# A summed term by term in the start-up of a fused graph block, with weights loaded in halves and wide matmuls on ones during the loads

## What was changed

- Weights are loaded in two halves each, not four quarters; `adj` is loaded ahead of the value weights, and the bias and the two scalars last, by SyncE, not by GpSimd.
- TensorE runs five 512-wide matmuls on ones while the loads run.
- L is turned in a row, into the banks where G was turned. A is summed term by term: `form_rows(kind, t)` adds one of the four terms to all block rows. G is turned between L's terms.
- `a_g_low` is waited for after two of the first pair's projections, not ahead of them; the scalars, the splits of the value weights and the squares of `adj` move to other places on ScalarE and VectorE.

```diff
@@ sync
-            for j in range(DC):
-                e = slice(j * P, (j + 1) * P)
-                sp.dma_start(raw[L][:, :, e], by_rows(w_lang_t)[:, :, e]).then_inc(S[f"ld_l_{j}"], 16)
-            for j in range(DC):
-                e = slice(j * P, (j + 1) * P)
-                sp.dma_start(raw[G][:, :, e], by_rows(w_grav_t)[:, :, e]).then_inc(S[f"ld_g_{j}"], 16)
+            for kind, w in ((L, w_lang_t), (G, w_grav_t)):
+                for half in range(2):
+                    e = slice(half * N, (half + 1) * N)
+                    sp.dma_start(raw[kind][:, :, e], by_rows(w)[:, :, e]).then_inc(S[f"ld_{KIND[kind]}_{half}"], 16)
             for c in range(C):
                 load(0, 0, c)
+            sp.dma_start(adj_raw[:], by_rows(adj)).then_inc(S["ld_adj"], 16)
             sp.dma_start(raw_v[:], by_rows(w_v)).then_inc(S["ld_wv"], 16)
             sp.dma_start(raw_o[:], by_rows(w_o_t)).then_inc(S["ld_wo"], 16)
-            sp.dma_start(adj_raw[:], by_rows(adj)).then_inc(S["ld_adj"], 16)
+            sp.dma_start(bias_b[:], bias.unsqueeze(0).broadcast_to([P, D])).then_inc(S["ld_bias"], 16)
+            sp.dma_start(scal[:, GATE:GATE + 1], gate_logit.to_broadcast([P, 1])).then_inc(S["ld_small"], 16)
+            sp.dma_start(scal[:, LSIG:LSIG + 1], log_sigma.to_broadcast([P, 1])).then_inc(S["ld_small"], 16)
@@ tensor
+            def turn_weights(kind, j):
+                pe.wait_ge(S[f"ld_{KIND[kind]}_{j // 2}"], 16)
+                if kind == G:
+                    pe.wait_ge(S["wn_l_lo"], j + 1)
+                for c in range(DC):
+                    mm = pe.transpose(turned_bank[j][:, c * P:(c + 1) * P], raw[kind][:, c, j * P:(j + 1) * P], ident[:])
+                mm.then_inc(S["mm_wt_" + KIND[kind]], 1)
+
+            def form_rows(kind, t):
+                pe.wait_ge(S[f"wn_{KIND[kind]}_lo"], t + 1)
+                passes = ((0, 0), (0, 1), (1, 0))
                 for i in range(DC):
-                    if kind == G:
+                    if kind == G and t == 0:
                         pe.wait_ge(S["a_l_lo"], i + 1)
-                    product(GRAMS[i][:, i * P:D], lambda a, t: wn[kind][a][:, t, i * P:(i + 1) * P],
-                            lambda a, t: wn[kind][a][:, t, i * P:D], DC, "mm_a_" + KIND[kind])
+                    for a, b in passes:
+                        mm = pe.matmul(GRAMS[i][:, i * P:D], wn[kind][a][:, t, i * P:(i + 1) * P], wn[kind][b][:, t, i * P:D],
+                                       start=(t == 0 and (a, b) == passes[0]), stop=(t == DC - 1 and (a, b) == passes[-1]))
+                    if t == DC - 1:
+                        mm.then_inc(S["mm_a_" + KIND[kind]], 1)
...
-            turn_weights(L)
-            turn_weights(G)
-            form_rows(L)
-            form_rows(G)
+            pe.wait_ge(S["c_ones"], 3)
+            for _ in range(WARM):
+                pe.matmul(turned_bank[3], ones_r[:], ones_r[:, 0:1].to_broadcast([P, D]), start=True, stop=True)
+            for j in range(DC):
+                turn_weights(L, j)
+            form_rows(L, 0)
+            form_rows(L, 1)
+            turn_weights(G, 0)
+            turn_weights(G, 1)
+            form_rows(L, 2)
+            turn_weights(G, 2)
+            turn_weights(G, 3)
+            form_rows(L, 3)
+            form_rows(G, 0)
+            form_rows(G, 1)
             form_low(L)
+            form_rows(G, 2)
+            form_rows(G, 3)
...
-            pe.wait_ge(S["a_g_low"], DC - 1)
             one_pair(0, 0, first=True)
@@ tensor, first pair
-                project_y(p, L)
+                    project_y(p, L, (0, 1))
+                    pe.wait_ge(S["a_g_low"], DC - 1)
+                    project_y(p, L, (2, 3))
@@ scalar
-            form_hi(G, (0, 1))
             normalise_h(0, 0)
-            form_hi(G, (2, 3))
+            raw_hi(wv_s, raw_v, "ld_wv", "c_wv_hi", (0, 1))
             form_low(L)
+            raw_hi(wv_s, raw_v, "ld_wv", "c_wv_hi", (2, 3))
+            form_hi(G, range(DC))
             halve(0, "mm_t", lambda j: GRAMS[j])
             form_low(G)
@@ vector
             turned_weights_lo(L)
-            turned_weights_lo(G)
+            turned_weights_lo(G, (0, 1))
             load_statistics(0, 0, range(C))
             mean_variance(0, st0, mv0, "stat0", "var0")
+            turned_weights_lo(G, (2, 3))
             shift(0, mv0, rs0, nm0, "rstd0", "norm0")
-            form_lo(L)
-            form_lo(G)
-            twice_rest(0, lambda j: GRAMS[j])
+            form_lo(L, range(DC))
+            form_twice(L)
+            square_adj()
+            raw_lo(wv_s, raw_v, "c_wv_hi", "c_wv_lo")
+            form_lo(G, range(DC))
+            twice_rest(0, lambda j: GRAMS[j], (0, 1))
...
```

More of the change, by code:

```diff
@@ L116, in adjacency_block @@
         wv_s, wo_s = v, h1s
-        names = """wait_carrier ld_x_0 ld_x_1 ld_x_2 ld_x_3 x_moved ld_adj ld_small ld_l_0 ld_l_1 ld_l_2 ld_l_3
-            ld_g_0 ld_g_1 ld_g_2 ld_g_3 ld_wv ld_wo st_out_0 st_out_1 st_out_2 st_out_3
+        names = """wait_carrier ld_x_0 ld_x_1 ld_x_2 ld_x_3 x_moved ld_adj ld_small ld_l_0 ld_l_1
+            ld_g_0 ld_g_1 ld_bias ld_wv ld_wo st_out_0 st_out_1 st_out_2 st_out_3
             c_inexact mm_inexact c_ident c_ones c_mask c_adj2 c_exp c_col
@@ L162, in adjacency_block @@
         GRAMS = [flat(gram[b][k]) for b in range(GP) for k in range(NC)]
-        turned_bank = [GRAMS, [ring[0][:], ring[1][:], ring[2][:], flat(rows)]]
+        turned_bank = [ring[0][:], ring[1][:], ring[2][:], flat(rows)]
         low_banks = [(ring[0][:], ring[1][:]), (ring[2][:], flat(rows))]
@@ L170, in low_place @@
             return low_banks[kind][1][:, (j - 1) * P:(2 * j - 1) * P]
+        WARM = 5
         LAST = PAIRS - 1
@@ L207, in _ @@
             by_rows = lambda w: w.rearrange("(c r) e -> r c e", r=P)
-            for j in range(DC):
-                e = slice(j * P, (j + 1) * P)
-                sp.dma_start(raw[L][:, :, e], by_rows(w_lang_t)[:, :, e]).then_inc(S[f"ld_l_{j}"], 16)
-            for j in range(DC):
-                e = slice(j * P, (j + 1) * P)
-                sp.dma_start(raw[G][:, :, e], by_rows(w_grav_t)[:, :, e]).then_inc(S[f"ld_g_{j}"], 16)
+            for kind, w in ((L, w_lang_t), (G, w_grav_t)):
+                for half in range(2):
+                    e = slice(half * N, (half + 1) * N)
+                    sp.dma_start(raw[kind][:, :, e], by_rows(w)[:, :, e]).then_inc(S[f"ld_{KIND[kind]}_{half}"], 16)
             for c in range(C):
                 load(0, 0, c)
+            sp.dma_start(adj_raw[:], by_rows(adj)).then_inc(S["ld_adj"], 16)
             sp.dma_start(raw_v[:], by_rows(w_v)).then_inc(S["ld_wv"], 16)
             sp.dma_start(raw_o[:], by_rows(w_o_t)).then_inc(S["ld_wo"], 16)
-            sp.dma_start(adj_raw[:], by_rows(adj)).then_inc(S["ld_adj"], 16)
-            sp.wait_ge(S["c_wv_lo"], 1)
+            sp.dma_start(bias_b[:], bias.unsqueeze(0).broadcast_to([P, D])).then_inc(S["ld_bias"], 16)
+            sp.dma_start(scal[:, GATE:GATE + 1], gate_logit.to_broadcast([P, 1])).then_inc(S["ld_small"], 16)
+            sp.dma_start(scal[:, LSIG:LSIG + 1], log_sigma.to_broadcast([P, 1])).then_inc(S["ld_small"], 16)
+            sp.wait_ge(S["c_wv_lo"], DC)
             for c in range(C):
@@ L261, in bank @@
                     after(pe, *prior)
-                else:
+                elif place >= 3 or not isinstance(p, int) or p > 0:
                     after(pe, name, 4, p + ahead - (place < 3), j + 1)
                 return ring[place % 3][:]
[L266 to L275, removed]
+            def turn_weights(kind, j):
[8 more added lines that the diff above has]
+                passes = ((0, 0), (0, 1), (1, 0))
                 for i in range(DC):
-                    if kind == G:
+                    if kind == G and t == 0:
                         pe.wait_ge(S["a_l_lo"], i + 1)
-                    product(GRAMS[i][:, i * P:D], lambda a, t: wn[kind][a][:, t, i * P:(i + 1) * P],
-                            lambda a, t: wn[kind][a][:, t, i * P:D], DC, "mm_a_" + KIND[kind])
+                    for a, b in passes:
[3 more added lines that the diff above has]
+                        mm.then_inc(S["mm_a_" + KIND[kind]], 1)
             def form_low(kind):
                 pe.wait_ge(S[f"a_{KIND[kind]}_hi"], DC)
+                pe.wait_ge(S["wn_g_lo"], 4 if kind == G else 2)
                 for j in range(1, DC):
@@ L313, in project_y @@
                         after(pe, "v_lo", C, p - 1, C)
-                    if kind == L and j == 2:
+                    if kind == L and j == 2 and not (isinstance(p, int) and p == 0):
                         after(pe, "hT_lo", DC, p, 3)
@@ L410, in one_pair @@
                     project_y(p, G)
-                    pe.wait_ge(S["c_wv_lo"], 1)
-                    pe.wait_ge(S["c_wo_lo"], 1)
+                    pe.wait_ge(S["c_wv_lo"], DC)
+                    pe.wait_ge(S["c_wo_lo"], DC)
                     for j in range(DC):
```

(71 more changed lines are left out.)

## What the kernel has to compute

```python
def attention(h, adj):                    # h is (32, 256, 512)
    z_l = h @ W_lang.T
    z_g = h @ W_grav.T
    v   = h @ W_V.T
    zn  = z_l / max(norm(z_l), 1e-8)
    A_l = relu(zn @ zn.T) * not_eye
    sq  = sum(z_g * z_g)
    A_g = exp(-relu(sq + sq.T - 2 * z_g @ z_g.T) / (2 * sigma * sigma)) * not_eye
    K   = w_l * rows_to_one(A_l * adj) + (1 - w_l) * rows_to_one(A_g * adj)
    return K @ v @ W_O.T                  # w_l = sigmoid(gate_logit), sigma = exp(log_sigma)

h = relu(layernorm(x));  x = x + attention(h, adj)
h = relu(layernorm(x));  out = x + (adj * adj).T @ h + bias
```

## The kernel as it stood

| | |
|---|---|
| median of 3 runs | 844.77 us (843.29 to 846.0) |
| profiled execution | 845.26 us |
| its span | 843.5 us |
| TensorE busy in the span | 816.7 us (97%) |
| VectorE, ScalarE, GpSimd busy | 73%, 46%, 30% |
| TensorE's share of the chain that ended last | 94% |
| mean granted TensorE clock | 0.993 |

### Profiler output for the unedited kernel

The page is one execution under the profiler, slowest core; times in us unless marked ns, Lnnn a source line. Parts: engine busy times, 40 slices in busy tenths (PEclk is TensorE's granted clock), DMA queues, the critical chain, the costliest instruction groups (busy, mean ns, idle before and its releaser), DMA issues.

```text
span 843.5 us, 12589 instructions
## 1 busy us (share of the span) xinstructions
PE 816.7 (97%) x3965; PEld 675.6 (80%) x3965; DVE 614.9 (73%) x1678; ACT 390.8 (46%) x693; POOL 254.6 (30%) x293
## 2 busy tenths in 40 slices
PE   6999999999999999999999999999999999999974
PEld 5878888888888888888888888888888888888852
DVE  4564858777785868778686877778687777958466
ACT  3644455453536445354635544453644535364232
POOL 1002051342315143341515234241613433151124
PEclk9999999999999999999999999999999999999988
DMA  8011003030020203011030202002020301101002
GB/s 272 2 51 51 1 1 100 1 101 0 26 74 0 99 0 99 0 56 44 0 99 0 99 0 93 6 12 87 0 99 0 99 0 44 56 0 51 1 1 101
DMA packets 24147, 38.53 MB, mean 46 GB/s; under 512 B 2304, under 2 KB 6656, under 8 KB 24128
## 3 DMA queue, kind: packets, MB, share of 16 engines
q1 hardware_dynamic: 23984, 38.02, 13.5%
q0 software_dynamic: 144, 0.26, 0.1%
HBM read 21.50 MB, written 16.78 MB: 45 GB/s over the span
## 4 chain that ended last, share of the span: by engine, by line
PE 94%; DVE 2%; ACT 2%; DMA 1%; issue 1%; POOL 0%; SPq 0%; DVEq 0%; POOLq 0%
PE ring L250 38%; PE gram L250 23%; PE ring L320 9%; PE gram L320 5%; PE gram L322 4%; PE ring L322 4%; PE gram L348 3%; PE gram L300 2%; PE gram L377 2%; PE rows L355 2%; DMA kernels<-in_w_lang_t 1%; PE ring L300 1%; PE ring L270 0%; ACT h L522 0%; DVE st L684 0%
## 5 line engine op out<-in xcount | busy, mean ns | idle before, releaser
L538 ACT ACTIVATE q_sb<-gram 128x512 f32<-128x512 f32 x64 | 38.0, 594 | 161.6 <-PE gram L250 161.5
L250 PE MATMUL ring<-w_vo_hi,hT_hi 128*128 128x512 f32 x256 | 105.2, 411 | 0.0
L250 PE MATMUL ring<-w_vo_half,hT_lo 128*128 128x512 f32 x256 | 100.5, 393 | 0.0
L250 PE MATMUL ring<-w_vo_lo,hT_hi 128*128 128x512 f32 x256 | 100.4, 392 | 0.0
L662 DVE TENSOR_TENSOR v_lo<-ring,v_hi 128x512 fp32r<-128x512 f32 x64 | 44.2, 690 | 76.5 <-ACT v_hi L499 76.5
L250 PE MATMUL gram<-y_hi,hT_hi 128*128 128x512 f32 x256 | 99.8, 390 | 0.0
L250 PE MATMUL gram<-y_hi,hT_lo 128*128 128x512 f32 x256 | 99.8, 390 | 0.0
L250 PE MATMUL gram<-y_lo,hT_hi 128*128 128x512 f32 x256 | 99.7, 389 | 0.0
L788 DVE SCALAR_TENSOR_TENSOR h1s_lo<-h,h1s_hi 128x512 fp32r<-128x512 f32 x64 | 44.9, 704 | 49.1 <-POOL h L197 48.7
L979 POOL TENSOR_SCALAR c_ve<-mv 128x4 f32<-128x4 f32 (+1 forms) x17 | 4.5, 264 | 250.7 <-DVE mv L695 250.7
L499 ACT ACTIVATE y_hi<-ring 128x512 fp32r<-128x512 f32 x83 | 49.1, 591 | 64.8 <-PE ring L322 63.6
(11 more groups left out here) (176 smaller groups left out, 1939.7 us busy)
## 6 DMA issues: line engine op xcount, KB each, us to landing
x_in<-in_x SPq DMA_DIRECT2D x64, 256.0 KB, 2.9
out<-x SPq DMA_DIRECT2D x60, 256.0 KB, 2.0
kernels<-in_w_lang_t SPq DMA_DIRECT2D x4, 256.0 KB, 3.8
x<-in_w_grav_t SPq DMA_DIRECT2D x4, 256.0 KB, 8.1
x_in<-in_w_v SPq DMA_DIRECT2D x1, 1024.0 KB, 7.7
q_sb<-in_w_o_t SPq DMA_DIRECT2D x1, 1024.0 KB, 9.9
out<-x_in SPq DMA_DIRECT2D x4, 256.0 KB, 3.3
bias_b<-in_bias POOLq DMA_DIRECT2D x1, 256.0 KB, 7.3
```

The source lines that it names most:

```text
L250: mm = pe.matmul(dst, lhs(a, t), rhs(b, t), start=(t == 0 and (a, b) == passes[0]), stop=(t == terms - 1 and (a, b) == passes[-1]))
L538: act.activation(q_sb[:, c, :], GRAMS[c], ACT.Copy).then_inc(S["q_copied"], 1)
```

## A guess before measuring

Only the start-up before the value product at 48.23 us changes; from there TensorE, 97% busy, is the chain. Terms: 6.5 - 2.0 - 1.2 + 1.0 + 1.5 = 5.8 us, from 844.77 to 839.0 us, range 836.5 to 842.0.

## Measured

Run time stayed within half a per cent, down by 0.27%.

| | before | after |
|---|---|---|
| median of 18 runs | 845.3 us (842.27 to 846.48) | 842.34 us (840.35 to 844.72) |
| ratio, 95% interval | | 0.9973 (0.9963 to 0.9984) |
| profiled execution, its span | 845.26 us, 843.5 us | 842.85 us, 840.9 us |
| first A's first matmul | 14.16 us | 8.66 us |
| second A's first matmul | 22.62 us | 21.19 us |

The kernel is faster by 0.16 to 0.37%, which is 1.4 to 3.1 us. In the two profiles the gain is 2.58 us at the value product (48.23 - 45.65) and 2.6 us at the end of the span (843.5 - 840.9): from the value product to the end it is 795.27 us before and 795.25 after.

What follows compares the result with a forecast made beforehand.

Steps and rivals of the forecast that it cites:

- the second A's wait: Start-up: the second A waits for the first A's banks, x's statistics ahead of it on VectorE; loses about 1.2 us.
- the second weight's turns: Start-up on TensorE: the second weight's 16 turns move inside the first A's terms; gives back about 2.0 us.
- the wait moved: Before the first projection: TensorE's 1.60 us wait for the second A's lower half goes, behind two projections; gains about 1.5.
- Warm matmuls: Start of the first A: four first matmuls, warmed up, last 0.39 us instead of 0.63; gains about 1.0 us.
- The first A 6.5 us earlier: Start-up on TensorE: with only the first weight turned, the first term starts near 8.0 us, not 14.51; gains 6.5.
- the landing at 6.3 us: Start-up loads: the first weight lands near 6.3 us, where its last quarter had ended at 9.51.
- The reason given: Start-up loads: half as many loads with rows twice as long, none issued by GpSimd, land the first weight near 6.3 us.

## Review

### Why the prediction was wrong

The prediction was 839.0 us (836.5 to 842.0), a gain of 5.8 us; measured were 842.34. In the profiles 2.58 us of gain arrived at the value product (the product of the two value weights, behind which both kernels take the same time).

**The main cause of the measured outcome.** The second A is formed in the banks (TensorE's output memory) of the first, so it can begin only when VectorE has split the first block row of the first A. The first A began 5.50 us earlier than before, at 8.66 us and not 14.16, but VectorE came to that split at 20.37 us, where it had been 20.43 before. So the second A began only 1.43 us earlier (21.19, not 22.62). Behind it 1.84 us came from a wait that was moved, and 0.69 were lost: 2.58 in all. These are readings of the two profiles; that VectorE's list is what holds the second A is shown by a run below.

**What failed: the second A's wait.** The prediction named it, "with x's statistics ahead of it on VectorE", and priced it at 1.2 us. TensorE stood idle for 2.42. It counted the statistics, but not that two of the second weight's splits and the shift for h, which needs GpSimd's power first (19.03 to 20.07 us), stood between them and the first A's split. VectorE worked off this list in its order: ScalarE began to round the first A at 17.64 us, VectorE came to it at 20.37. The Trainium skill says in TensorE: Matmul & The Clock Gate, section "Architectural detail: the array is 16× 32×32, not 1× 128×128", that ScalarE and VectorE are strict first in, first out; the trace agrees, with those two times.

That VectorE's list holds the second A is shown: with the first pair's statistics left out (mean and variance set to constants, so that VectorE neither computes them nor waits for GpSimd behind them), the idle time fell to 0.47 us, and the kernel took 839.23 us, against 842.34. In its profile the value product started at 42.57 us, not 45.65; 2.40 of these 3.08 us lie behind the first A's start, the rest comes from a load that landed earlier there. With all work kept and x's statistics moved ahead of the second weight's first two splits, the kernel took 839.50 us; its one profile, with 0.96 us ahead of the value product, accounts for about a third of the 2.8 us gained, and the rest is open.

The wait is the largest of the missed terms, not the only one. Of it the prediction had already taken off 1.2, so it lacked 1.22 us here; it lacked 1.0 us each for the next two terms below, and 0.69 for the losses behind the second A. Two terms, the second weight's turns and the wait moved, came out better by 0.71 together.

**The wait also cost clock in part of the profiles.** Behind idle times of 1.35 to 2.47 us the granted clock fell to 0.50, which is 1.2 GHz, in four of seven profiles (the kernel after and six edits of it). The second A's first 24 matmuls then took 5.42 to 5.59 us where 4.02 were taken otherwise (in three of them; the fourth formed A by block rows). In the profile of the kernel after itself it did not fall. Of its 18 executions, the six with a mean granted clock of 0.986 or 0.987 have a median of 844.08 us, the other twelve (0.988 to 0.991) 842.11. The prediction had no such term.

**Warm matmuls, 1.0 us: measured 0.** The kernel without the five matmuls on ones took 842.29 us. In the profile of the kernel after the ones ended at 4.41 us, the first weight came at 5.33, and the first A's first matmuls lasted 0.78 and 0.63 us, in place of 0.39 to 0.40 from 11.4 us on. The Trainium skill, TensorE: Matmul & The Clock Gate, section "What's actually happening", has the throttled clock as the default, which activity releases; the trace agrees, as the pace of the matmuls doubled about 9.9 us, in the middle of unbroken work, and not with the ones.

**The first A 6.5 us earlier: 5.5.** It began at 8.66 us, not 14.16. The direction was right: only one weight must be turned ahead of it (the second weight's turns had stood there for 3.8 us), and it lands earlier; its first half is there at 5.3 us in this profile, and at 4.3 to 4.8 in others with the same loads. This is read from the profiles; no run turned the second weight ahead of the first A again. Of the 1.0 us that is missing, 0.35 is the start that the sum went by, 14.51 us from the chain of waits, where the first matmul began at 14.16. For the landing at 6.3 us the prediction had no row; the whole weight landed at about 6.8, and the first A began 1.9 us behind it, not 1.7. The reason given, fewer and longer loads and none by GpSimd, was not borne out by either alone: with the weights loaded in quarters again the kernel took 842.87 us, with the small loads issued by GpSimd again 842.60. Both together were not tried.

**The second weight's turns between the terms of the first A, 2.0 us: measured 1.63** (0.82 and 0.81). **The wait for the second A's lower half, which moved behind two of the first pair's projections, 1.5 us: 1.84** from h's turns (its transposes) to the first projection. These two held. Not foreseen were 0.33 us in which h's turns wait for the split of the second A, whose block rows now end together, and 0.42 us for a bank that the split of h holds.

With the measured sizes the sum is 5.50 - 4.07 - 0.35 + 1.84 - 0.34 = 2.58 us, which is the gain in the profiles: the first A's start, the stretch from there to the second A (the turns and the wait above all), from there to h's turns, from there to the first projection, and from there to the value product.

### What to carry to other kernels

When work moves earlier on the engine that sets the time, list what stands ahead in the program of each engine that must answer it: here VectorE's statistics of x, two splits and a round through GpSimd stood ahead of the one split that TensorE needed, and took back 2.42 us of 5.50. Price such a wait by walking that list with its durations, not by the last item alone. And look at the pace behind a new idle time: here waits of 1.35 to 2.47 us cost another 1.4 to 1.6 us in four of seven profiles, in which the granted clock fell behind them.

### What was not expected of the hardware

- The granted clock fell to 0.50 behind short idle times: after 2.40 us at once (the first 512-wide matmul 0.76 us), after 2.47 within 0.3 us, after 2.15 some 1.2 us later, after 1.35 some 0.6 us later; after 2.42 us in two other profiles, and after 0.47, it held. Run times spread over 840.35 to 844.72 us in 18 executions with the wait, 838.57 to 839.44 in six without it. The mean granted clock of the executions goes with this, but no run set it apart from the rest. In the four profiles with a fall the first A had run at the faster pace from its first matmul, in the two with 2.42 us it had not; whether the two are linked is open.
- At the start the granted clock is given as 1.00 in every stretch, also from 8 to 9 us, where 512-wide matmuls lasted 0.63 us: there the matmul's duration tells the pace, the clock column does not.
- Beside three small loads issued by GpSimd, 0.26 MB in all, the transfers ran at 124 to 161 GB/s for three microseconds, where they ran at 300 to 371 GB/s with SyncE alone. With SyncE alone and the weights in quarters there was a stretch of 133 GB/s too, of one microsecond.
